# Stores of the expert stages issued by ScalarE in place of SyncE

### What is the reference?

```python
logits_fk = einsum('bsd,nd->bsn', x @ W_fk + b_fk, emb_fk_n)   # the same for rk
w_fk, _ = topk_sparsify(softmax(logits_fk), 4)
w_rk, _ = topk_sparsify(softmax(logits_rk), 4)
def feature_fn(x, neurons, weights):                 # neurons (128, 192, 128)
    all_h = einsum('bsd,ndr->bsnr', x, neurons)
    return einsum('bsnr,bsn->bsr', all_h, weights)
def restore_fn(h, neurons, weights):                 # neurons (128, 128, 192)
    all_out = einsum('bsr,nrd->bsnd', h, neurons)
    return einsum('bsnd,bsn->bsd', all_out, weights)
out = restore_fn(feature_fn(x, f_know, w_fk), r_know, w_rk)
```

### Which lines change?

The stores of the four expert stages leave SyncE's program. ScalarE issues each of them right after the second product copy of a chunk, once that copy's own semaphore has counted up. The waits for the loads and for free output buffers stay as they are.

```diff
@@ SyncE, experts(st)
-                def store(c):
-                    g = st.chunk0 + c
-                    sp.wait_ge(S["mm_evac"], st.unit0 + 2 * c + 2)
-                    sp.dma_start(chunk(st.dst, st.order[c]), st.YB[:, g % 2].rearrange("p (g d) -> p g d", g=4)).then_inc(S[f"stored{g % 2}"], 16)
                 for c in range(NX):
                     load(c)
...
                 for c in range(st.chunks):
                     if c + NX < st.chunks:
                         load(c + NX)
-                    store(c)
@@ ScalarE, experts(st), product(u)
                     act.wait_ge(S["mm_done"], n + 1)
                     nc.scalar.copy(st.YB[:, g % 2, u % 2 * 2 * st.n:(u % 2 + 1) * 2 * st.n], PB[2 + n % 4][:, 0:2 * st.n]).then_inc(S["mm_evac"], 1)
+                    if u % 2 == 1:
+                        act.wait_ge(S["mm_evac"], n + 1)
+                        act.dma_start(chunk(st.dst, st.order[u // 2]), st.YB[:, g % 2].rearrange("p (g d) -> p g d", g=4)).then_inc(S[f"stored{g % 2}"], 16)
```

### What did one profiled run look like?

The page is one execution under the profiler, slowest core; times in us unless marked ns, Lnnn a source line. Parts: engine busy times, 40 slices in busy tenths (PEclk is TensorE's granted clock), DMA queues, the critical chain, the costliest instruction groups (busy, mean ns, idle before and its releaser), DMA issues.

```text
span 627.4 us, 16466 instructions
## 1 busy us (share of the span) xinstructions
PE 424.2 (68%) x5533; PEld 309.3 (49%) x5533; DVE 338.9 (54%) x1273; ACT 250.4 (40%) x743; POOL 360.5 (57%) x578
## 2 busy tenths in 40 slices
PE   2899999999998737439996898600378627783000
PEld 2778888888886513126765676500144303341000
DVE  2558888888887578984432554200442234771332
ACT  0424354444544120016674577500288714663000
POOL 1234345464553477777502777776777777761773
PEclk9999999999999655559998799955599857896555
DMA  7113457667663229979854587699788627893332
GB/s 218 48 37 95 142 182 255 214 225 248 207 230 93 82 91 239 233 230 260 286 188 145 162 240 241 182 411 423 270 280 267 207 99 225 287 297 142 102 99 57
DMA packets 60727, 124.55 MB, mean 199 GB/s; under 512 B 13351, under 2 KB 31317, under 8 KB 59957
## 3 DMA queue, kind: packets, MB, share of 16 engines
q1 hardware_dynamic: 46325, 88.43, 44.6%
q0 software_dynamic: 10880, 22.30, 12.0%
q10 hardware_dynamic: 3456, 12.98, 5.7%
HBM read 71.74 MB, written 51.94 MB: 197 GB/s over the span
## 4 chain that ended last, share of the span: by engine, by line
POOL 26%; PE 11%; issue 11%; DMA 7%; DVE 6%; ACT 4%; ACTq 1%; POOLq 0%; DVEq 0%; SPq 0%
POOL G L1156 15%; POOL xs L1152 10%; PE PB L650 7%; PE PB L632 3%; DMA zs<-ROOM 3%; DMA G<-ys,IDX 2%; DMA ROOM<-xs 1%; ACT ROOM L773 1%; ACT XBT L765 1%; DVE RA L875 1%; DVE RA L873 1%; DVE RA L871 1%; DVE SV L878 1%; DVE KLO L884 1%; ACT X L344 1%
## 5 line engine op out<-in xcount | busy, mean ns | idle before, releaser
L632 PE MATMUL PB<-CST,ROOM 128*96 128x128 f32 (+1 forms) x396 | 76.3, 307 | 75.3 <-issue 45.4
L650 PE MATMUL PB<-W,XBT 96*32 96x128 f32 (+1 forms) x2080 | 102.3, 330 | 30.8 <-ACT XBT L765 23.0
L632 PEld LDWEIGHTS PB<-CST,ROOM 128*96 128x96 f32 (+1 forms) x396 | 42.5, 140 | 111.0 <-issue 90.5
L1156 POOL DMA_INDIRECT G<-ys,IDX x68 | 65.6, 965 | 52.2 <-DMA ys<-ROOM 31.8
L650 PEld LDWEIGHTS PB<-W,XBT 96*32 96x32 f32 (+1 forms) x2080 | 57.8, 117 | 61.1 <-ACT XBT L765 35.0
L1156 POOL DMA_INDIRECT G<-zs,IDX x68 | 65.2, 959 | 36.9 <-issue 36.3
L773 ACT COPY ROOM<-PB 128x256 f32<-128x256 f32 (+1 forms) x132 | 56.3, 427 | 64.2 <-PE PB L650 53.8
L1152 POOL DMA_INDIRECT xs<-HSTG,IDX x68 | 67.4, 992 | 22.7 <-issue 20.4
L1152 POOL DMA_INDIRECT xs<-X,IDX x68 | 67.7, 995 | 20.2 <-issue 19.9
L765 ACT COPY XBT<-PB 96x512 f32<-96x512 f32 (+1 forms) x132 | 63.3, 479 | 28.5 <-PE PB L632 25.9
L1138 POOL TENSOR_TENSOR W<-W 119x1 f32<-119x1 f32 x38 | 8.8, 231 | 99.3 <-DVE W L947 81.8
(11 more groups left out here) (163 smaller groups left out, 831.2 us busy)
## 6 DMA issues: line engine op xcount, KB each, us to landing
ROOM<-xs SPq DMA_DIRECT2D x33, 384.0 KB
zs<-ROOM SPq DMA_DIRECT2D x33, 384.0 KB
W<-rknow SPq DMA_DIRECT2D x4, 3072.0 KB, 25.9
ys<-ROOM SPq DMA_DIRECT2D x33, 256.0 KB
ROOM<-xs SPq DMA_DIRECT2D x33, 256.0 KB
W<-xt SPq DMA_DIRECT2D x19, 357.0 KB, 4.1
xs<-G ACTq DMA_DIRECT2D x12, 544.0 KB, 4.7
W<-fknow SPq DMA_DIRECT2D x16, 384.0 KB, 5.9
```

What stands on the lines that cost most here:

```text
L632: last = tr(PB[g % 2][0:st.m, t * 128:(t + 1) * 128], XB[:, c % NX, at:at + st.m], ID)
L650: last = mm(PB[2 + n % 4][b * BS:(b + 1) * BS, g * st.n:(g + 1) * st.n], XBT[0:st.m, n % 2, col:col + BS], w[:, at:at + st.n], start=(cc = ...
L1156: pool.indirect_dma_start(out=G[:, t % 3, k, 0:cols], out_offset=None, in_=src, in_offset=bass.IndirectOffsetOnAxis(ap=IDX[:, t, q, k:k + ...
```

### How fast was the old version?

| | before |
|---|---|
| time, median of 3 runs (lowest, highest) | 630.64 us (628.18, 633.77) |
| the profiled execution, its span | 630.36 us, 627.4 us |
| busy share PE / DVE / ACT / POOL | 68% / 54% / 40% / 57% |
| 300 to 337 us (first expert stage): PE busy, ACT busy, DMA share | 34.22 us, 26.61 us, 0.61 |
| 530 to 575 us (last expert stage): PE busy, ACT busy, DMA share | 35.09 us, 28.68 us, 0.74 |
| store issues of L420, each | 0.33 to 0.34 us |
| time of the chain of waits from 516 us in stores of `zs` | 15.8% |

### What did the forecast say?

The prediction took the first and last expert stages as the path to the end, with ScalarE holding up TensorE in the first and setting the pace in the last. Sum: 630.6 + 2 + 2.5 - 4 = 631 us, range 625.5 to 638.

### What happened to the run time?

The edit cost 1.7% of the run time.

The changed kernel takes 641.32 us (median of 4 runs, 639.24 to 641.98) where the kernel before took 629.41 us beside it (627.87 to 633.77): a ratio of 1.0172, 95% interval 1.0112 to 1.0232. It is slower, by 1.1 to 2.3%.

What follows compares the result with a forecast made beforehand.

Steps and rivals of the forecast that it cites:

- Which stages count: Expert stages: only the first and last lie on the path to the end; nothing counted for the two middle ones.
- The price at a hold, first stage: First expert stage: wait and issue on ScalarE cost 0.5 us at each of four holds, 2 us more.
- The last stage's own price: Last expert stage: the same 0.5 us at about five holds, 2.5 us more.
- The give-back of 4 us: Last stage: stores on their own queue land sooner, returning half of ScalarE's 8.1 us wait for output buffers, about 4 us.
- The way to the slower side: Last stage: queue gives nothing back, ScalarE pays all 16 issues, 8 us; 640.6 us; slower by over 1%: 0.21.

### Why was the prediction wrong?

The prediction was 631 us with a range of 625.5 to 638; the kernel took 641.3 us, where the kernel before took 629.4 us beside it. Two steps carry most of the miss: 4 us that a queue of their own was to give back did not come, and 4.5 us of lower TensorE clock were not in the sum. The main cause of the slowdown: in the first and the last expert stage ScalarE sets TensorE's pace wherever it copies weight sets (such a place is called a hold below), and there the change puts a wait for its own copy, an issue of 0.34 us, and the read of the offsets at which the next weight sets lie, which had run partly under the copy, one behind another. TensorE waited 5.9 us longer for ScalarE in these two stages, and its own work took 4.5 us longer at a lower clock, out of 12.8 us between the two profiled executions. A wait for the copy and a small transfer put into ScalarE's program, with all stores left to SyncE, gave 644.4 us, so the stores' second queue is not needed for the loss. The wait alone gave 633.0 us and the transfer alone 631.5 us, against 629.2 to 629.9 us for the kernel before beside them.

- *Which stages count.* Right. The prediction counted nothing for the two middle stages, which run beside GpSimd's gathers and scatters; with the change in those alone the kernel took 628.7 us against 629.9.
- *The price at a hold, first stage.* The mechanism was right, the size too small. The prediction put 0.5 us on each of four holds of the first stage, 2 us together. At the second of these holds the changed kernel took 1.44 us from the product copy to the next weight copy, where the kernel before took 0.78; TensorE's waits for ScalarE grew from 3.4 to 6.5 us there, that is 3.1 us. The estimate had the issue (0.34 us, as forecast), but priced the wait without the offset read of 0.56 us that it uncovers.
- *TensorE's clock.* Missing from the sum. After the longer pause at the second hold the clock stood at 1.2 GHz between 308 and 311 us, where the kernel before had 2.4 GHz behind its shorter one. TensorE's busy time for the same work rose by 1.7 us in the first stage and 2.8 us in the last: 4.5 us in all. Half clock followed none of the first stage's four holds in the kernel before, nor with the wait alone or the small transfer alone; it followed one with the change and two with wait and transfer together. That the longer pauses bring the clock down is read from these traces side by side; no run changed the clock alone. The Trainium skill describes such a gate in "TensorE: Matmul & The Clock Gate", section "What's actually happening": activity releases the throttle, and a clock fallen after idle time is its rule as well. The traces here show its two levels, and the fall came behind a hold in which TensorE still worked for 3.87 of 5.40 us.
- *The last stage's own price.* The prediction put 2.5 us on five holds; TensorE's waits for ScalarE grew from 10.2 to 13.0 us, 2.8 us. The size came near, but it is not a test of the term alone: the 2.8 us are what is left after ScalarE's waits for output buffers had become shorter, and with the wait alone the same waits of TensorE stood at 10.0 us.
- *The give-back of 4 us.* This is the step that failed outright. A queue of their own was to let the stores land sooner. The stores on which the chain rests in the last stage, its very last one left out, took 4.74, 5.33 and 5.33 us before, and 4.41, 4.60 and 6.17 us after: 15.4 and 15.2 us together. ScalarE's wait for the buffers did fall from 8.1 to 5.7 us, but with all stores in SyncE's queue it fell as well, to 5.0 us with the wait alone and to 1.9 us with the wait and the small transfer. So the fall does not need the second queue; that a slower ScalarE fills its buffers less often would explain it. None of it shortened the stage, which grew by 5.8 us. The last store of the first stage even took longer to land, 3.03 us instead of 2.04, while in all three kernels with a wait or a transfer added and the stores on SyncE it took 2.05 to 2.18 us; in the two other kernels with the stores on ScalarE it took 4.39 us (issued one copy later) and 3.21 us (SyncE's loads held back). That is 1 us of the loss, and the one part that goes with the second queue. The Trainium skill says in "DMA: Bandwidth & Descriptors", section "Issuing engines are not separate DMA queues", that transfers of different issuers run on the same 16 DMA engines and only issue time is saved; the 15.4 and 15.2 us agree with it.
- *The way to the slower side.* The prediction named 640.6 us, from 16 issues paid in full in the last stage. The time came near by luck. That the queue gives nothing back was right; the 8 us were not, as TensorE's waits for ScalarE grew by only 2.8 us in the last stage, and about half of the loss lay in the first stage.

What is not settled: why wait and transfer together cost 15 to 16 us when they cost 4 and 1.4 us apart, though at the holds of the first stage TensorE's pauses grew by 3.6 us with both against 2.9 us apart. The clock explains most of the surplus in the first stage; it does not explain the 3.1 us that the middle of that kernel took longer. And when SyncE was made to wait for both product copies ahead of each load, the kernel took 650.1 us; the trace of its fastest execution doesn't show why.

### What carries over to other kernels?

Before an issue moves to a computing engine, look at what its sequencer does under the running instruction at the places where that engine is on the chain: in this kernel a wait for the engine's own result laid open the offset read and the issue that could have been hidden there. Price it at the holds and not by the engine's share of busy time, which was 40% here. A second queue brought no faster stores here, so do not count on it to give back a wait for buffers without a row that shows transfers standing behind one another; and where TensorE pauses in a hold, leave a term for its clock.

### What did the runs show of the hardware?

- A DMA issue of 0.33 us on ScalarE ran wholly under a copy of 0.37 us when nothing made it wait (issue at 301.32, copy at 301.31 us). The same issue behind a wait for that copy started 0.04 us after its end.
- An offset read by ScalarE's sequencer took 0.55 us before and 0.56 us after (medians of 23), more than the copy of 0.37 us under which it can run.
- With TensorE's idle time within the second hold at 1.21 us, where it had been 0.55, 3 us at half clock followed, and none at the three other holds of the changed kernel's first stage, one of which had a pause of 1.62 us. With the wait and the small transfer it was two of four holds (first products of 1.94 and 1.71 us where 1.08 is usual); it is not a fixed price but one that comes and goes.
